# A mixture-of-experts tail on eight cores: waits by chunk, the first expert ahead of the router, a sum and store in two parts

## The edit

The second product waits for the GELU chunk by chunk, and its loop runs over the chunks outside and the two halves of the tokens inside. `mix0` moves ahead of the logits and the gates in the order of the steps. The gates are transposed into bank SA[1] and the bias product goes into SA[2] (both were W banks), with semaphores of their own; the bias product moves from before `mix2` to behind it. In `mix8` the second half of the tokens goes into SA[0], the sum of the first half starts on a semaphore of its own, and the output is stored in two transfers, one for each half. Two matrix products that ran ahead of the logits without their result being used (`KEEP_WARM`) are dropped.

```diff
--- before.py
+++ after.py
@@ -47,7 +47,7 @@
 PICKED_LEN_ROW = 48
 WIDE_BANKS = 2
 
-KEEP_WARM = {"turn": 10, "out_product": 2, "up": 2, "down": 2, "lin_kv": 2, "lin_out": 2, "out_turn": 2, "logits": 2}
+KEEP_WARM = {"turn": 10, "out_product": 2, "up": 2, "down": 2, "lin_kv": 2, "lin_out": 2, "out_turn": 2}
 
 STACKED_GROUPS = [g for g in range(GROUPS) if g >= PICKED_GROUPS]
 MINUS_ONES = float(np.array([0xBF80BF80], np.uint32).view(np.float32)[0])
@@ -222,18 +222,20 @@
     if kind == "gates":
         return {"gates": 1}, []
     if kind == "gates_turn":
-        return {"gates_turned": 1}, [("gates_turned", 1)]
+        return {"gates_turned": 1}, []
     if kind == "prepare":
         return {"prepared": 1}, []
     if kind == "expert_bias":
-        return {"expert_mixed": 1}, [("expert_mixed", 1)]
+        return {"expert_mixed": 1}, []
     if kind == "expert":
         n, w = {}, []
         if p["e"] < EXPERTS:
             n["prob"] = CHUNKS
         if p["e"] >= 1:
-            n["expert_mixed"] = 1
-            w.append(("expert_mixed", 1))
+            n["expert_mixed"] = TT if p["e"] == EXPERTS else 1
+            w.append(("expert_mixed", n["expert_mixed"]))
+        if p["e"] == EXPERTS:
+            n["last_half"] = 1
         return n, w
     if kind == "double":
         return {"doubled": 1}, []
@@ -455,10 +457,10 @@
     add("logits", "r", ["h3"])
     add("gates", "g")
     for e in range(EXPERTS + 1):
-        add("expert", f"mix{e}", [f"mix{e - 1}", "g"] + ["bias"] * (e >= 2) if e else ["r"], e=e)
-        if e == 1:
-            add("gates_turn", "gt", ["g", "mix1"])
-            add("expert_bias", "bias")
+        add("expert", f"mix{e}", [f"mix{e - 1}", "g"] + ["bias"] * (e >= 3) if e else ["h3"], e=e)
+        if e == 2:
+            add("gates_turn", "gt", ["g"])
+            add("expert_bias", "bias", ["gt", "mix2"])
     add("store", "store", [f"mix{EXPERTS}"])
     return out
 
@@ -513,8 +515,8 @@
 a4e2/2 a4v1 a4e2/3 a4r1 a4e3/0 a4e3/1 a4e3/2 a4v2 a4e3/3 a4r2 a4v3 a4r3 o4t o4 n13s n13 q4 a5q a5ql a5qs0 a5qs1
 a5m0/0 a5m0/1 a5m0/2 p5 a5m0/3 a5s0 a5m1/0 a5m1/1 a5m1/2 a5m1/3 a5n0 a5e0/0 a5m2/0 a5m2/1 a5s1 a5e0/1 a5m2/2 a5m2/3
 a5s2 a5e0/2 a5m3/0 a5n1 a5e0/3 a5m3/1 a5e1/0 a5m3/2 a5m3/3 a5n2 a5e1/1 a5v0 a5e1/2 a5e1/3 a5r0 a5s3 a5n3 a5e2/0
-a5e2/1 a5v1 a5e2/2 a5e2/3 a5r1 a5e3/0 a5e3/1 a5e3/2 a5v2 a5e3/3 a5r2 a5v3 a5r3 o5t o5 n14s n14 h3 r g mix0 mix1 gt
-bias mix2 mix3 mix4 mix5 mix6 mix7 mix8 store
+a5e2/1 a5v1 a5e2/2 a5e2/3 a5r1 a5e3/0 a5e3/1 a5e3/2 a5v2 a5e3/3 a5r2 a5v3 a5r3 o5t o5 n14s n14 h3 mix0 r g mix1 gt
+mix2 bias mix3 mix4 mix5 mix6 mix7 mix8 store
 """.split()
 
 
@@ -696,6 +698,8 @@
         sem = {n: nc.alloc_semaphore(n) for n in counted}
         wide_full = nc.alloc_semaphore("wide_full")
         tile_full = nc.alloc_semaphore("tile_full")
+        gates_out = nc.alloc_semaphore("gates_out")
+        bias_out = nc.alloc_semaphore("bias_out")
         prob_full = nc.alloc_semaphore("prob_full")
         dve_chain = nc.alloc_semaphore("dve_chain")
         pool_chain = nc.alloc_semaphore("pool_chain")
@@ -819,8 +823,9 @@
 
                 def store(st):
 
-                    sp.wait_ge(sem["expert_mixed"], st.own["expert_mixed"])
-                    sp.dma_start(out_tok, X[:, :, :]).then_inc(stored, 16)
+                    for t in range(TT):
+                        sp.wait_ge(sem["expert_mixed"], st.own["expert_mixed"] - TT + t + 1)
+                        sp.dma_start(out_tok[:, t, :], X[:, t, :]).then_inc(stored, 16)
 
                 kinds = {"load": load, "queries": queries, "keys": keys, "lengths": lengths, "negatives": negatives,
                          "store": store}
@@ -835,7 +840,7 @@
                             load_mats(i)
                     for e in EXPERTS_AFTER.get(st.name, ()):
                         sp.dma_start(EXPERT[:, :, e, :], expert_mats[:, :, e, :]).then_inc(experts_loaded, 16)
-                sp.wait_ge(stored, 16)
+                sp.wait_ge(stored, 16 * TT)
 
             @block.tensor
             def _(pe):
@@ -1224,20 +1229,19 @@
                 def gates_turn(st):
 
                     pe.wait_ge(sem["gates"], st.own["gates"])
-                    bank = wide(st.w)
-                    for t in range(TT):
-                        last = pe.transpose(bank[0:EXPERTS, t * 128:(t + 1) * 128], G[:, t, :], identf[:, :])
-                    last.then_inc(wide_full, 1)
+                    pe.wait_ge(sem["stile"], by[f"a5m{GROUPS - 1}/{GROUP - 1}"].end["stile"])
+                    for t in range(TT):
+                        last = pe.transpose(SA[1][0:EXPERTS, t * 128:(t + 1) * 128], G[:, t, :], identf[:, :])
+                    last.then_inc(gates_out, 1)
 
                 def expert_bias(st):
 
                     pe.wait_ge(sem["gates_turned"], st.own["gates_turned"])
                     pe.wait_ge(rows_loaded, 32)
-                    bank = wide(st.w)
-                    for t in range(TT):
-                        last = pe.matmul(bank[:, t * 128:(t + 1) * 128], GT[:, t * 128:(t + 1) * 128],
+                    for t in range(TT):
+                        last = pe.matmul(SA[2][:, t * 128:(t + 1) * 128], GT[:, t * 128:(t + 1) * 128],
                                          FC2B[:, :], start=True, stop=True)
-                    last.then_inc(wide_full, 1)
+                    last.then_inc(bias_out, 1)
 
                 def expert(st):
 
@@ -1246,7 +1250,6 @@
                     if e == 0:
                         pe.wait_ge(experts_loaded, 16 * EXPERTS)
                     if e >= 1:
-                        pe.wait_ge(sem["prob"], st.own["prob"])
                         bank = wide(w)
                     for c in range(CHUNKS):
                         if e < EXPERTS:
@@ -1256,13 +1259,19 @@
                             pe.matmul(ST[n % EXP_BANKS][:, 0:T], EXPERT[:, 0, e, c * 128:(c + 1) * 128], XT[0][:, :],
                                       start=True, stop=True).then_inc(prob_full, 1)
                         if e >= 1:
-
-                            for i in range(c * TT, (c + 1) * TT):
-                                t, d = i // CHUNKS, i % CHUNKS
+                            pe.wait_ge(sem["prob"], by[f"mix{e - 1}"].base["prob"] + c + 1)
+                            for t in range(TT):
+                                if e == EXPERTS and t:
+                                    bank = SA[0]
+                                elif e == EXPERTS:
+                                    bank = W[w % 2]
                                 last = pe.matmul(bank[:, t * 128:(t + 1) * 128],
-                                                 HB[0][:, (e - 1) % 2, d, t * 128:(t + 1) * 128],
-                                                 EXPERT[:, 1, e - 1, d * 128:(d + 1) * 128],
-                                                 start=(d == 0), stop=(d == CHUNKS - 1), skip_group_check=True)
+                                                 HB[0][:, (e - 1) % 2, c, t * 128:(t + 1) * 128],
+                                                 EXPERT[:, 1, e - 1, c * 128:(c + 1) * 128],
+                                                 start=(c == 0 and (t == 0 or e == EXPERTS)),
+                                                 stop=(c == CHUNKS - 1), skip_group_check=True)
+                                if (e, c, t) == (EXPERTS, CHUNKS - 1, 0):
+                                    last.then_inc(sem["last_half"], 1)
                     if e >= 1:
                         last.then_inc(wide_full, 1)
 
@@ -1432,7 +1441,8 @@
 
                 def gates_turn(st):
 
-                    act.activation(GT[:, :], wide(st.w)[0:EXPERTS, 0:T], ACT.Copy).then_inc(sem["gates_turned"], 1)
+                    act.wait_ge(gates_out, 1)
+                    act.activation(GT[:, :], SA[1][0:EXPERTS, 0:T], ACT.Copy).then_inc(sem["gates_turned"], 1)
 
                 def expert(st):
 
@@ -1955,8 +1965,9 @@
 
                 def expert_bias(st):
 
-                    own(st, "gates", "residual")
-                    dve.tensor_tensor(X[:, :, :], tokens(wide(st.w)), X[:, :, :], ALU.add) \
+                    own(st, "gates", "residual", "expert_mixed")
+                    dve.wait_ge(bias_out, 1)
+                    dve.tensor_tensor(X[:, :, :], tokens(SA[2]), X[:, :, :], ALU.add) \
                        .then_inc(sem["expert_mixed"], 1)
 
                 def expert(st):
@@ -1964,12 +1975,18 @@
                     e = st.e - 1
                     if e < 0:
                         return
-                    w = tokens(wide(st.w))
                     own(st, "expert_mixed", "gates", "residual")
-                    for t in range(TT):
+                    if st.e == EXPERTS:
+                        dve.wait_ge(sem["last_half"], 1)
+                    w = tokens(W[st.w % 2] if st.e == EXPERTS else wide(st.w))
+                    for t in range(TT):
+                        if st.e == EXPERTS and t:
```

(5 more changed lines are left out.)

## What the kernel has to compute

```python
D, H, E, K, DFF = (128, 16, 8, 2, 512)

def _fuse_moe(x, ln_g, ln_b, rw, rb, fc1_w, fc1_b, fc2_w, fc2_b):
    h = _ln(x, ln_g, ln_b)
    logits = h @ rw.T + rb
    vals, idx = jax.lax.top_k(logits, K)
    gates = jax.nn.softmax(vals, axis=-1)
    N = x.shape[0] * x.shape[1]
    hf = h.reshape(N, D)
    h1 = jax.nn.gelu(jnp.einsum('nd,efd->enf', hf, fc1_w) + fc1_b[:, None, :], approximate=False)
    eo = jnp.einsum('enf,edf->end', h1, fc2_w) + fc2_b[:, None, :]
    idx_f = idx.reshape(N, K)
    gates_f = gates.reshape(N, K)
    gathered = eo[idx_f, jnp.arange(N)[:, None], :]
    mixed = (gathered * gates_f[..., None]).sum(axis=1).reshape(x.shape)
    return x + mixed
```

## The kernel as it stood

| what | value |
|---|---|
| median of 3 runs | 292.81 us (292.63 to 293.21) |
| the profiled execution | 293.79 us; span of its slowest core 291.9 us (cores 288.3 to 291.9) |
| TensorE busy over the span | 246.6 us, 84% |
| chain that ended last, its two costliest lines | L1262 (second product) 5%, L1256 (first product) 5% |
| granted TensorE clock from 251.0 to 292.0 us | 1.00 |
| logits product starts / gates are finished | 255.25 us / 259.10 us |
| the last second product (`mix8`) | 286.98 to 289.00 us |
| the last two sums on VectorE | 289.04 to 289.65 us |
| the store | issued at 289.67 us, lands 1.9 us later |

### One profiled run, no edit

The page is one execution under the profiler, slowest core; times in us unless marked ns, Lnnn a source line. Parts: engine busy times, 40 slices in busy tenths (PEclk is TensorE's granted clock), DMA queues, the critical chain, the costliest instruction groups (busy, mean ns, idle before and its releaser), DMA issues. The chain is left out here.

```text
span 291.9 us, 5226 instructions; the slowest of 8 cores (288.3 to 291.9 us)
## 1 busy us (share of the span) xinstructions
PE 246.6 (84%) x1805; PEld 153.9 (53%) x1805; DVE 165.9 (57%) x583; ACT 122.7 (42%) x254; POOL 48.8 (17%) x123
## 2 busy tenths in 40 slices
PE   5789987898988997668978887878987799889995
PEld 2446444554645774344534544436633464478885
DVE  6698267963336946789564465448733882341111
ACT  6426723564423553224713221134752169254441
POOL 7811020400320110202004220210101010000000
PEclk9979999999997999999999999959999789999999
DMA  6140693400002400040010000003200100000000
GB/s 153 40 120 1 207 317 110 148 1 0 11 18 51 151 3 0 16 159 1 4 26 2 0 0 3 0 18 81 102 1 2 27 1 3 1 2 0 0 2 18
DMA packets 10209, 13.15 MB, mean 45 GB/s; under 512 B 1104, under 2 KB 7368, under 8 KB 10056
## 3 DMA queue, kind: packets, MB, share of 16 engines
q1 hardware_dynamic: 10040, 12.79, 14.9%
q10 hardware_dynamic: 144, 0.04, 0.1%
HBM read 10.27 MB, written 0.13 MB: 36 GB/s over the span
## 5 line engine op out<-in xcount | busy, mean ns | idle before, releaser
L1377 ACT ACTIVATE P<-ST 128x512 f32<-128x512 f32 (+1 forms) x96 | 51.6, 583 | 24.5 <-PE ST L1063 14.7
L862 PE MATMUL SA<-max_pick,identb 128*128 128x512 bf16 x154 | 38.6, 379 | 0.0
L1843 DVE TENSOR_REDUCE NEG<-SA 128x2 f32<-128x512 f32 x48 | 29.4, 681 | 0.8 <-PE SA L1017 0.8
L1515 POOL TENSOR_TENSOR RS<-MV,minus_half 128x2 f32<-128x2 f32 x15 | 10.6, 706 | 99.0 <-DVE MV L1665 99.0
L1100 PE MATMUL W<-P,V 128*32 128x256 f32 (+1 forms) x384 | 24.9, 376 | 1.5 <-ACT P L1377 1.1
L1839 DVE CUSTOM_DVE_ANT_0 HB<-SA,mask_q 128x256 f32<-128x256 f32 x64 | 22.7, 420 | 0.9 <-PE SA L1017 0.5
L1017 PE MATMUL SA<-PK,PQ 128*128 128x256 bf16 (+1 forms) x96 | 17.0, 281 | 6.2 <-DVE NEG L1843 3.0
L1355 ACT ACTIVATE PQ<-W,ones_row 64x512 bf16<-64x512 f32 x20 | 13.6, 682 | 20.1 <-PE W L961 19.9
L1443 ACT ACTIVATE HB<-ST,COL 128x256 f32<-128x256 f32 x32 | 15.1, 475 | 16.1 <-PE ST L1256 16.1
L1848 DVE COPY OG<-W 128x256 f32<-128x256 f32 x24 | 10.2, 425 | 20.2 <-PE W L1100 20.2
L862 PEld LDWEIGHTS SA<-max_pick,identb 128*128 128x128 bf16 x154 | 15.1, 98 | 11.6
(11 more groups left out here) (259 smaller groups left out, 435.7 us busy)
## 6 DMA issues: line engine op xcount, KB each, us to landing
EXPERT<-in_expert_mats SPq DMA_DIRECT2D x8, 512.0 KB, 4.8
ROW<-in_rows SPq DMA_DIRECT2D x1, 1796.0 KB
SQ<-Q SPq DMA_DIRECT2D x36, 32.0 KB
MAT<-in_mats SPq DMA_DIRECT2D x2, 512.0 KB, 11.9
MAT<-in_mats SPq DMA_DIRECT2D x1, 768.0 KB, 12.8
MAT<-in_mats SPq DMA_DIRECT2D x1, 704.0 KB, 4.9
SK<-K SPq DMA_DIRECT2D x18, 32.0 KB
MAT<-in_mats SPq DMA_DIRECT2D x1, 516.0 KB, 13.8
```

The costliest lines, as they stand in the source:

```text
L862: pe.matmul(SA[0][:, :], identb[:, :], max_pick[:, :, :].rearrange("p j c -> p (j c)"), start=True, stop=True)
L1377: act.activation(P[:, *probs(st.g, st.k, 0, used)], ST[n % EXP_BANKS][:, 0:used], ACT.Exp, scale=ATTN_SCALE).then_inc(sem["prob"], 1)
L1843: ins = dve.tensor_reduce(dst, tile, AX.X, ALU.max)
```

## Expected

TensorE was taken to set the time from 255 us to the end. Savings of 2.4 + 0.8 + 0.6 + 0.2 less 0.2 us give 3.8 us, so 292.8 becomes 289.0 us, between 288.0 and 290.6.

## On the chip

Faster: a run takes 1.5% less time than it did.

The changed kernel takes 288.78 us (median of 4 runs, 287.85 to 289.68) where the kernel before takes 293.01 us (292.63 to 293.92). The ratio is 0.9851, with a 95% interval of 0.9806 to 0.9896: 1.5% faster, 4.2 us by the medians. The profiled execution has a span of 286.4 us, 5.5 us less than before. One run in this document, of the kernel with the waits by chunk alone, was in a slower state (293.75 us, with granted clocks down to 0.949) and is left out of that kernel's median and ratio.

The account below looks back on a forecast made before the run.

Parts of the forecast that it names:

- Borders between experts: Six borders from mix2 to mix8: TensorE no longer waits for the last GELU, 0.40 us each, 2.4 us saved.
- Start of the second expert: At mix1, which started at 258.30 though the four first products need only until 257.47: the same wait goes, 0.8 us saved.
- Gates and bias product: Between 258.30 and 263.45 us, with mix1: waits for the turned gates and a free bank end, 0.6 us saved.
- Sum and store in two parts: At the kernel's end: one half's sum and store start before the last product, about 0.2 us saved.
- The added waits on TensorE: One added wait for each of 32 chunks on TensorE: 0.2 us lost, an estimate.
- The rival: TensorE idles from 254.6 to 255.25 us, its clock halves for 10 us: about 5 us lost, 294 us; slower given 0.04.

## Afterwards

### Why the prediction was right

The prediction said 289.0 us, in a range of 288.0 to 290.6, by a sum of five terms. The kernel takes 288.78 us. The cause of the gain is the wait by chunk: TensorE, which sets the time in this tail, no longer stands still at the start of each expert until ScalarE has finished all four GELU chunks of the expert before. With only that wait and the order of its loop changed in the old kernel, the stretch from the last normalised tokens to the end fell from 36.7 to 33.5 us, and with the whole change to 32.7 us; with that wait alone put back into the changed kernel it rose to 35.3 us. That the median lies within 0.2 us of the forecast is partly luck, as the four runs spread from 287.85 to 289.68 us. The stretch is the better test: it became 4.05 us shorter, where the terms add up to 3.8 us.

1. **Borders between experts, forecast 2.4 us.** A step took 3.92 us before for four chunks of 0.88 us, because the next step began 0.1 us after the last GELU had ended. Between the same events the traces show 0.40 us saved at each border, 2.4 us at six. The last GELU of an expert now ends 2.6 us before its product reads it. The Trainium skill, in "Perfetto Trace Analysis", section "Identifying Performance Opportunities", says to look for the gaps of the busiest engine and the semaphore that ends each, and that the same gap repeated can mean too few buffers. The first part fits this trace: the gap of TensorE at each border ends 0.1 us behind ScalarE's last GELU. The second is not the reason here: the gap at every border went away in the old kernel with the same banks, by a wait for a quarter of the data at a time.

2. **Start of the second expert, forecast 0.8 us.** The first four products of the first expert were done before, but the second expert had to wait for the last GELU. It now starts 2.25 us behind the normalised tokens, before 3.11 us: 0.86 us. That moving the logits behind the first expert only shifts work was right too: with logits, gates and the two unused products put ahead of the first expert again the tail took 32.70 us against 32.66.

3. **Gates and bias product, forecast 0.6 us.** The forecast was that the waits for the turned gates and a free bank end. The traces show 0.62 us saved, and with these two products put back in their old banks, both between the steps of the second and the third expert, the tail was 0.71 us longer. There the bank came last, 0.1 us behind the turned gates; what the new bank and the later place are worth apart stays open. The gates were forecast to arrive just when they are needed; they were finished 0.1 us before they were read, and TensorE did not stall.

4. **Sum and store in two parts, forecast 0.2 us.** From the last product's end to the end of the span it is 2.74 us, before 2.90 us: 0.16 us. The size came out (the spans are given to 0.1 us), the mechanism only in part: one half's sum and store were forecast to begin ahead of the last product. The sum does, by 0.09 us; the first transfer is issued 0.29 us behind the last product's end. The last sum ends 0.52 us behind that product, before 0.65 us, which is 0.13 of the 0.16 us; from the last sum to the end of the span it is 2.22 us, before 2.25 us. The 64 KB transfers land 1.6 us after their issue, the 128 KB one took 1.9 us, but the second small one is issued only behind the first, at 284.3 us, 0.1 us after its sum's end. So halving the bytes took 0.3 us of 1.9 off a transfer, and most of it did not go with the size. The Trainium skill ("DMA: Bandwidth & Descriptors", "Anatomy of one DMA") states a large fixed part as well, for transfers issued by GpSimd; this store is issued by SyncE.

5. **The added waits on TensorE, forecast to cost 0.2 us.** This step missed: they cost nothing that shows. A chunk takes 0.88 us with one wait and with two, and without this term the forecast's sum is 4.0 us, where the traces show 4.05.

The rival, that TensorE's granted clock falls to half when the two unused products ahead of the logits are gone, did not come about. TensorE was idle for 0.66 us in front of the first expert, and the clock was 1.00 in each stretch from 252.0 to 283.7 us. What such a fall would have cost was therefore not measured. The lines of the changed kernel's view by stretches (stretch, its length, busy time and count of each engine, granted clock, DMA share, GB/s):

```profile
252.00:253.70 1.70, 0.67 (x3) 0.28 (x2) 0.73 (x2) 0.53 (x1) 0.00 (x0) 1.00 0.00 0
253.70:256.00 2.30, 2.21 (x13) 1.95 (x13) 0.00 (x0) 1.51 (x5) 0.00 (x0) 1.00 0.00 0
256.00:264.00 8.00, 8.00 (x56) 7.34 (x55) 3.56 (x21) 4.47 (x10) 0.69 (x1) 1.00 0.01 2
264.00:272.00 8.00, 8.00 (x56) 7.50 (x55) 1.78 (x6) 3.99 (x9) 0.00 (x0) 1.00 0.00 0
272.00:283.70 11.70, 11.66 (x84) 10.90 (x83) 2.03 (x8) 5.51 (x12) 0.00 (x0) 1.00 0.00 1
```

The parts overlap: in this stretch the waits by chunk in the old kernel save 3.17 us and the rest of the change with the old wait 1.45 us, 4.62 together, but the whole change saves 4.05. When the old wait is there, the logits product and the bias product, moved to where it stands, fill some of it; without it there is nothing to fill. In the kernel with the wait put back, the stretch from the normalised tokens to the second expert became 0.45 us shorter, not 0.86, and no idle time came back at the border behind the bias product.

The profiled spans differ by 5.5 us, more than the change explains. The other 1.45 us lie ahead of the tail, in code that did not change but for the two unused products, which delay nothing there. Averaged over the eight cores that point is reached 0.36 us earlier; over the cores of the old kernel alone it varies from 251.54 to 255.19 us.

### What to carry to other kernels

When one engine alternates between two products and another turns the first into the second's input, let the second product wait for the piece that it reads, not for the whole set, and let its loop take the pieces in the order in which they are finished: here 0.40 us at each of six borders and 0.86 us at the start, in a stretch where the first engine sets the time. Read an idle row labelled "issue" against the end of the last producer's record: if it ends 0.1 us behind it at every repetition, suspect a wait, and take the wait out to see: here the idle time went with it. Reordering work on the engine that is the limit may only shift it: the first expert ahead of the logits was worth 0.04 us once the gap was closed, while with the old wait in place the start of the second expert came 0.45 us earlier, as the logits filled part of the gap.

### What was not expected of the hardware

A second satisfied wait for each chunk left no trace in TensorE's cadence: 0.88 us for six records, as with one wait, and the same in the changed kernel when the added waits were taken out again. It had been put at 0.2 us over the 32 chunks.
